# Every second expert unit's weighted rows added to a sum array in memory by indirect transfers

## The chip, the cores and the metric

One core of one Trainium2 chip. The metric is device microseconds of one execution of the whole program; the table below has the median of three runs and the one profiled execution.

## The reference, cut to what matters

A network of four layers over x of 4 x 1024 tokens with 128 features: attention A, a mixture-of-experts feed-forward layer (FFN), attention B, and the same FFN again with the same weights. The FFN is:

```python
    def _L0_ffn_ref(x, gate_w, w1, w2):
...
        k = int(EXPERT_CAP * t / NUM_EXPERTS)
        scores = jnp.einsum('ntd,de->nte', x, gate_w)
        probs = jax.nn.softmax(scores, axis=-1)
        probs = jnp.transpose(probs, (0, 2, 1))
        g, m = jax.lax.top_k(probs, k)
        xin = jax.vmap(lambda xb, mb: xb[mb])(x, m)
        h = jax.nn.gelu(jnp.einsum('nekd,edf->nekf', xin, w1))
        h = jnp.einsum('nekf,efd->nekd', h, w2)
        weighted = g[..., None] * h
        flat_idx = (m + jnp.arange(n, dtype=m.dtype)[:, None, None] * t).reshape(-1)
        out = jnp.zeros((n * t, d), dtype=jnp.float32).at[flat_idx].add(weighted.reshape(-1, d))
        out = out.reshape(n, t, d)
        return out.astype(jnp.bfloat16)
...
    x = x + _L0_ffn_ref(_layernorm(x, axis=-1), L0_ffn_gate_w, L0_ffn_w1, L0_ffn_w2)
```

Each of 8 experts takes, in each of 4 batches, the 256 tokens (k) with the largest probability for it, and adds its weighted rows of 128 back at the tokens' places. A token can be taken by several experts of a batch, or by none.

## The kernel before, in words

`build` runs attention A, `ffn`, attention B and `ffn` again. `ffn` has two stages, each a block with its own order of work on every engine: `ffn_route` (L557) normalizes x, computes the gates, stores rows of 136 numbers (128 features and 8 weights) to `xn` in memory from SP's queue, searches the 256 tokens of each expert on VectorE and leaves two lists, `idx` (row numbers in memory) and `token` (token numbers in the batch). `ffn_experts` (L863) then goes through 32 units, n = 8 b + u for batch b and expert u. CH is 2: a unit's 256 rows are two chunks of 128 partitions.

For each unit, GpSimd issues two indirect gathers (L906) of 128 rows each into one of XB = 6 buffers `xg`; the gather of unit n + 6 waits for unit n's `y_lo`, since the weights are read from `xg` until then. All products are made in fp16 high and low parts, three products each. TensorE runs, in iteration n: `down(n)` (24 products into psY, L937), `up(n + 2)` (12 products of 256 columns into psH, L926), `turn(n + 3)` (two transposes of gathered rows, L917), and `back(n)`: 32 products of 128 columns (L954), in which a matrix of zeros and ones, `place`, puts the unit's weighted rows y_hi and y_lo at their tokens and adds them up in the PSUM tiles psA over all 8 units of the batch. ScalarE runs `weigh(n)` (y_hi, L988), `gelu(n + 2)` (L981), `cast(n + 3)` (xg_hi, L976). VectorE runs `weigh_low(n)` (y_lo, L1028), `places(n + 1)` (L1021), `split_high(n + 2)` (hid_hi, L1011), `low(n + 3)` (xg_lo, L1006), `split_low(n + 2)` (hid_lo, L1015); behind unit 2 of the next batch comes `finish` (x plus the rounded sums, L1038, in the first FFN with statistics for the next layer, L172), and behind unit 7 comes `close` (psA rounded to bf16, L1047). Each queue runs in the order written. SP stores finished batches of x in the last FFN (L1078).

The two instructions of VectorE and TensorE that tie a batch's end to the next unit are

```python
        need(dve, s_back, 2 * ((b + 1) * E - 1) + h + 1)
        nc.vector.tensor_copy(flat(rounded[h][:]), psA[h][:]).then_inc(s_round, 1)
```

and, in `back`, the wait of the first unit of a batch for `s_round`.

## Time and profile before

| | |
|---|---|
| median of 3 runs | 1332.32 us (1327.09 to 1332.88) |
| profiled execution | 1330.69 us, of it the span 1328.8 us |
| TensorE busy | 960.7 us, 72% of the span |
| VectorE busy | 990.6 us, 75% |
| ScalarE busy | 657.9 us, 50% |
| GpSimd busy | 751.9 us, 57% |
| experts stages | about 237 to 410 us and 1158 to 1325 us of the span |

The profile is one execution. Its page gives each engine's busy time, the span in 40 slices with busy tenths and the granted clock of TensorE, the groups of instructions, and the DMA issues. Other views show the same execution as a timeline (start, duration, instruction, idle time before it and what ended that), as sums over a stretch, or as the chain of work that ended last. PE is TensorE, PEld its weight load, DVE VectorE, ACT ScalarE, POOL GpSimd, SP SyncE; a q behind the name is the engine's queue. L954 is line 954 of the kernel.

### The profile page before, as it was taken

What the parts mean: (1) busy time and instruction counts of PE and PEld (TensorE: products, weight loads), DVE (VectorE), ACT (ScalarE), POOL (GpSimd) and SP (SyncE); (2) the same over time, 40 slices, a digit from 0 to 9 for tenths busy, and PEclk for the clock granted to TensorE, in tenths of its full rate; (3) what the DMA queues carried; (4) which work ended last, traced back from release to release, by engine and by line L of the source; (5) the groups of instructions that cost most, each with busy time, mean ns of one, the idle gap of its engine ahead of it and who ended that gap; (6) DMA issues with size and microseconds to landing.
All of it is one profiled execution on the core that took longest, in us unless ns stands there. A gap on an engine that the chain in (4) does not pass through costs nothing. (4 is left out here: it accounts for less than half of the span.)

```text
span 1328.8 us, 27951 instructions
## 1 busy us (share of the span) xinstructions
PE 960.7 (72%) x10758; PEld 734.9 (55%) x10758; DVE 990.6 (75%) x2194; ACT 657.9 (50%) x1265; POOL 751.9 (57%) x406
## 2 busy tenths in 40 slices
PE   3656211699995688898888888888888840189997
PEld 1222110599884256565666666666656630089996
DVE  5588778478885277777887787787977958668786
ACT  2776310243331366676666666676666740044442
POOL 0455100544410898988989989889998300164440
PEclk9888555799997599999999999999999965599999
DMA  8000020111100198998999999999999912011111
GB/s 298 1 0 1 1 68 0 35 31 32 29 17 0 49 169 155 162 158 157 161 183 176 161 162 162 168 166 168 176 169 165 174 20 67 7 40 45 33 48 35
DMA packets 336275, 127.86 MB, mean 96 GB/s; under 512 B 309392, under 2 KB 326800, under 8 KB 335888
## 3 DMA queue, kind: packets, MB, share of 16 engines
q1 hardware_dynamic: 332048, 117.16, 48.4%
q0 software_dynamic: 4096, 8.92, 2.5%
q8 instruction: 87, 1.43, 0.4%
q14 instruction: 44, 0.36, 0.1%
HBM read 18.81 MB, written 6.55 MB: 19 GB/s over the span
## 5 line engine op out<-in xcount | busy, mean ns | idle before, releaser
L906 POOL DMA_INDIRECT xg<-xn,idx x128 | 139.9, 1093 | 262.2 <-DVE y_lo L1028 116.3
L1214 PE MATMUL psO<-v_hi,pT_hi 128*128 128x128 f16 x1152 | 202.2, 220 | 68.8 <-DMA pT_lo<-p_lo 67.1
L1229 DVE TENSOR_TENSOR p_lo<-psS,p_hi 128x1024 f16<-128x1024 f32 x144 | 176.0, 1222 | 79.5 <-ACT p_hi L1275 78.2
L1214 PE MATMUL psO<-v_hi,pT_lo 128*128 128x128 f16 x1152 | 202.0, 220 | 0.0
L1214 PE MATMUL psO<-v_lo,pT_hi 128*128 128x128 f16 x1152 | 201.8, 220 | 0.0
L1267 ACT ACTIVATE psS<-psS,nmax 128x1024 f32<-128x1024 f32 (+7 forms) x256 | 184.6, 725 | 8.9 <-DVE nmax L1222 8.8
L1222 DVE TENSOR_REDUCE nmax<-psS 128x1 f32<-128x1024 f32 (+7 forms) x256 | 180.6, 742 | 9.4 <-PE psS L1181 9.4
L1214 PEld LDWEIGHTS psO<-v_hi,pT_hi 128*128 128x128 f16 x1152 | 113.0, 98 | 89.8 <-DMA pT_lo<-p_lo 81.7
L1423 POOL TENSOR_TENSOR turned<-straight,cos 128x1024 f32<-128x1024 f32 x48 | 113.0, 2354 | 64.7 <-ACT straight L1283 64.6
L1275 ACT ACTIVATE p_hi<-psS 128x1024 f16<-128x1024 f32 x144 | 147.0, 1021 | 0.3
L1179 PE MATMUL psS<-qk_hi,qk_hi 128*128 128x512 f16 (+3 forms) x384 | 127.7, 333 | 11.1 <-DVE p_lo L1229 5.7
L1425 POOL TENSOR_TENSOR swapped<-swapped,sin 128x1024 f32<-128x1024 f32 x48 | 112.9, 2353 | 37.5 <-DMA swapped<-straight 37.5
L954 PE MATMUL psA<-y_hi,place 128*128 128x128 f16 x1024 | 121.8, 220 | 13.8 <-DVE y_lo L1028 12.7
L1179 PE MATMUL psS<-qk_lo,qk_hi 128*128 128x512 f16 (+3 forms) x384 | 127.4, 332 | 0.0
L1179 PE MATMUL psS<-qk_hi,qk_lo 128*128 128x512 f16 (+3 forms) x384 | 125.6, 331 | 0.0
L954 PE MATMUL psA<-y_lo,place 128*128 128x128 f16 x1024 | 121.2, 219 | 0.0
L1429 POOL TENSOR_TENSOR qk_hi<-turned,swapped 128x1024 f16<-128x1024 f32 x48 | 115.4, 2404 | 3.8
L1214 PEld LDWEIGHTS psO<-v_hi,pT_lo 128*128 128x128 f16 x1152 | 113.2, 98 | 0.0
L1214 PEld LDWEIGHTS psO<-v_lo,pT_hi 128*128 128x128 f16 x1152 | 113.2, 98 | 0.0
L1430 POOL TENSOR_TENSOR turned<-turned,swapped 128x1024 f32<-128x1024 f32 x48 | 112.9, 2352 | 0.0
L988 ACT ACTIVATE y_hi<-psY,xg 128x128 f16<-128x128 f32 x128 | 40.1, 364 | 143.5 <-PE psY L937 143.5
L954 PEld LDWEIGHTS psA<-y_hi,place 128*128 128x128 f16 x1024 | 98.6, 98 | 21.4 <-DVE y_lo L1028 18.3
(227 smaller groups left out, 2832.0 us busy)
## 6 DMA issues: line engine op xcount, KB each, us to landing
swapped<-straight SPq DMA_DIRECT2D x96, 256.0 KB, 3.9
xn<-xs SPq DMA_DIRECT2D x8, 544.0 KB, 5.6
w_raw<-in_w SPq DMA_DIRECT2D x2, 2048.0 KB, 10.4
pT_hi<-p_hi SPq DMA_TRANSPOSE x144, 3.9
pT_lo<-p_lo SPq DMA_TRANSPOSE x144, 3.4
x<-in_x SPq DMA_DIRECT2D x4, 512.0 KB, 5.4
xg<-xn,idx POOLq DMA_INDIRECT x128, 2.6
out<-x SPq DMA_DIRECT2D x4, 512.0 KB, 4.4
```

Of the source, the lines that this page charges most:

```text
L906: pool.indirect_dma_start(xg[n % XB][:, c, :], None, xn_dram, bass.IndirectOffsetOnAxis(ap=idx[:, c, n:n + 1], axis=0)).then_inc(s_xg[n % ...
L954: last = pe.matmul(psA[h][:, t * P:(t + 1) * P], place[n % 2][:, c, at:at + P], r[n % 2][:, c, :], start=(u == 0 and t == 0 and c == 0 and ...
L1179: pe.matmul(bank[:, base + c:base + end], l[r][1 + g][:, rows], rr[r][0][:, c:end], start=(i == 0), stop=(i == 2 and end < width))
L1214: last = pe.matmul(psO[:, z * P:(z + 1) * P], p[:, at + i, :], v[r][:, i, cols], start=(i == 0 and m == 0), stop=(i == q and m == 2))
L1222: last = nc.vector.reduce_max(nmax[:, u, z:z + 1], bank_of(u)[:, columns(at, q)], AX_X, negate=True)
L1229: nc.vector.tensor_tensor(p_lo[r][:], bank_of(u)[:], p_hi[r][:], ALU.subtract).then_inc(s_lo, 1)
L1267: last = nc.scalar.activation(tile, tile, ACT.Exp, bias=nmax[:, u, z:z + 1], scale=1.0, accum_out=rowsum[:, u, z:z + 1])
L1275: nc.scalar.activation(p_hi[r][:], bank_of(u)[:], ACT.Copy).then_inc(s_hi, 1)
L1423: nc.gpsimd.tensor_tensor(from_cos[:], straight[p % 2][:], w["cos"][:], ALU.mult).then_inc(s_pool, 1)
L1425: nc.gpsimd.tensor_tensor(from_sin[:], from_sin[:], w["sin"][:], ALU.mult).then_inc(s_pool, 1)
L1429: nc.gpsimd.tensor_tensor(hi[:], from_cos[:], from_sin[:], ALU.add).then_inc(s_pool, 1)
L1430: nc.gpsimd.tensor_tensor(from_cos[:], from_cos[:], from_sin[:], ALU.add).then_inc(s_pool, 1)
```

## The change

Of the 32 units the 15 even ones other than 30 (SENT) no longer go through `back`. ScalarE writes their weighted rows whole, in fp32, to one of two buffers `weighed` (`weigh_whole`), and GpSimd adds them with two indirect transfers per unit (`send`) to the rows `idx` of an array `sums` in memory. All adds issued earlier must have landed before a unit's adds are issued. The send of unit n stands in GpSimd's queue behind the gather of unit n + 6. The other 17 units go as before and keep their own count (`placed`). The sum array is cleared in the routing stage: GpSimd writes zeros into a tile and SP stores it four times. For each batch SP waits until all its adds have landed and until `rounded` of the batch before is written, and loads the batch's 512 KB of sums into an SBUF tile; `close` adds them to psA in the place of its copy. `close` moves behind unit 0 of the next batch and `finish` behind its unit 3. Cut to its core (`ffn` and `build` also pass the new array on):

```diff
         whole, coarse, fine = sb("whole", [P, T * ROWS]), sb("coarse", [P, T * ROWS], F16), sb("fine", [P, T * ROWS], F16)
         is_coarse, moved = (sb(n, [P, B, T * E, COARSE], F16) for n in ("is_coarse", "moved"))
         is_fine = sb("is_fine", [P, B, T * E, FINE], F16)
+        zeros = sb("zeros", [P, S])
         psT = [ps(f"psT{i}", [P, S]) for i in range(2)]
         psL, psC, psK = (ps(n, [P, 512]) for n in ("psL", "psC", "psK"))
...
         s_xT, s_xhi, s_xlo, s_lg, s_gate = sem("xT"), sem("x_hi"), sem("x_lo"), sem("logits"), sem("gate")
         s_xn, s_sub, s_exp, s_pairs, s_gates = sem("xn_dram"), sem("sub"), sem("exp"), sem("pairs"), sem("gates_in_rows")
         s_key, s_cnt, s_count = sem("key"), sem("cnt"), sem("count")
-        s_slot, s_back, s_moved, s_listed, s_token = sem("slot"), sem("slots_back"), sem("moved"), sem("listed"), sem("token")
+        s_slot, s_back, s_moved, s_listed = sem("slot"), sem("slots_back"), sem("moved"), sem("listed")
+        s_zeros, s_cleared = sem("zeros"), sem("sums_cleared")
         xn_tiles = xn_dram.rearrange("(t p) c -> p t c", p=P)
         rounds = net.steps_of // TRIES
...
@@ -622,11 +624,16 @@
         with nc.Block() as block:
             @block.sync
             def _(sp):
+                need(sp, s_zeros, 1)
+                for b in range(B):
+                    sp.dma_start(sum_dram.rearrange("(t p) c -> p t c", p=P)[:, b * T:(b + 1) * T, :],
+                                 zeros[:].rearrange("p (t c) -> p t c", t=T)).then_inc(s_cleared, 16)
                 need(sp, s_gates, B)
                 for b in range(B):
                     xs_done(sp, b)
                     sp.dma_start(xn_tiles[:, b * T:(b + 1) * T, :], xs[:, b * T:(b + 1) * T, :]).then_inc(s_xn, 16)
                 need(sp, s_xn, 16 * B)
+                need(sp, s_cleared, 16 * B)
             @block.tensor
             def _(pe):
...
@@ -687,6 +694,7 @@
             @block.gpsimd
             def _(pool):
+                nc.gpsimd.memset(zeros[:], 0.0).then_inc(s_zeros, 1)
                 need(pool, s_pairs, 1)
                 for b in range(B):
                     nc.gpsimd.tensor_scalar(xs[:, b * T:(b + 1) * T, P:ROW].rearrange("p (q h) e -> p q h e", h=HALVES),
...
     LOOK = 2
     XB = 6
     UNITS = B * E
     HALF_T = T // 2
+    SENT = frozenset(n for n in range(UNITS) if n % 2 == 0 and n != UNITS - 2)
+
+    def sent(n):
+
+        return sum(i in SENT for i in range(n))
+
+    def placed(n):
+
+        return n - sent(n)
+
     with ExitStack() as ctx:
         sb, ps, sem = net.makers(ctx)
         xg = [sb(f"xg{i}", [P, CH, ROW]) for i in range(XB)]
...
@@ -876,6 +894,8 @@
         y_hi, y_lo = ([sb(f"y_{n}{i}", [P, CH, P], F16) for i in range(2)] for n in ("hi", "lo"))
         place = [sb(f"place{i}", [P, CH, S], F16) for i in range(2)]
+        weighed = [sb(f"weighed{i}", [P, CH, P]) for i in range(2)]
+        sums = sb("sums", [P, T, P])
         rounded = [sb(f"rounded{i}", [P, HALF_T, P], BF16) for i in range(2)]
         psX = ps("psX", [P, 512])
         psH = [ps(f"psH{i}", [P, FC * CAP]) for i in range(2)]
...
@@ -885,11 +905,26 @@
         s_xT, s_xhi, s_xlo, s_h, s_gelu = sem("xg_T"), sem("xg_hi"), sem("xg_lo"), sem("h"), sem("gelu")
         s_hhi, s_hlo, s_y, s_yhi, s_ylo = sem("hid_hi"), sem("hid_lo"), sem("y"), sem("y_hi"), sem("y_lo")
         s_place, s_back, s_round, s_added, s_out = sem("place"), sem("rows_back"), sem("rounded"), sem("added"), sem("stored")
+        s_weighed, s_sums = sem("weighed"), sem("sums_loaded")
+        s_sent = [sem(f"sent{i}", swdge=True) for i in range(2)]
         def need(eng, s, n):
             if n > 0:
                 eng.wait_ge(s, ONE + n)
+
+        def y_taken(eng, n):
+
+            if n in SENT:
+                need(eng, s_weighed, CH * sent(n + 1))
+            elif n >= 0:
+                need(eng, s_ylo, placed(n + 1))
+
+        def all_sent(eng, k):
+
+            for i in range(2):
+                if (k + 1 - i) // 2:
+                    eng.wait_ge(s_sent[i], 16 * CH * ((k + 1 - i) // 2))
         def weight(n, c):
...
@@ -900,12 +935,22 @@
             @block.gpsimd
             def _(pool):
-                for n in range(UNITS):
-                    need(pool, s_ylo, n - XB + 1)
+                def send(n):
+                    k = sent(n)
+                    all_sent(pool, k)
                     for c in range(CH):
-                        pool.indirect_dma_start(xg[n % XB][:, c, :], None, xn_dram,
-                                                bass.IndirectOffsetOnAxis(ap=idx[:, c, n:n + 1], axis=0)
-                                                ).then_inc(s_xg[n % XB], 16)
+                        pool.indirect_dma_start(sum_dram, bass.IndirectOffsetOnAxis(ap=idx[:, c, n:n + 1], axis=0),
+                                                weighed[k % 2][:, c, :], None, compute_op=ALU.add).then_inc(s_sent[k % 2], 16)
+
+                for n in range(UNITS + XB):
+                    y_taken(pool, n - XB)
+                    if n < UNITS:
+                        for c in range(CH):
+                            pool.indirect_dma_start(xg[n % XB][:, c, :], None, xn_dram,
+                                                    bass.IndirectOffsetOnAxis(ap=idx[:, c, n:n + 1], axis=0)
+                                                    ).then_inc(s_xg[n % XB], 16)
+                    if n - XB in SENT:
+                        send(n - XB)
             @block.tensor
             def _(pe):
...
@@ -929,7 +974,7 @@
                 def down(n):
                     need(pe, s_hlo, n + 1)
-                    need(pe, s_ylo, n)
+                    y_taken(pe, n - 1)
                     for c in range(CH):
                         for f in range(FC):
                             col = (n % E * FC + f) * P
...
@@ -940,20 +985,21 @@
                     last.then_inc(s_y, 1)
                 def back(n):
-                    b, u = divmod(n, E)
-                    need(pe, s_ylo, n + 1)
-                    need(pe, s_place, n + 1)
+                    b, j = n // E, placed(n)
+                    first, last_one = j == placed(b * E), j + 1 == placed((b + 1) * E)
+                    need(pe, s_ylo, j + 1)
+                    need(pe, s_place, j + 1)
                     for h in range(2):
-                        if u == 0:
+                        if first:
                             need(pe, s_round, 2 * (b - 1) + h + 1)
                         for t in range(HALF_T):
                             at = (h * HALF_T + t) * P
                             for c in range(CH):
                                 for i, r in enumerate((y_hi, y_lo)):
-                                    last = pe.matmul(psA[h][:, t * P:(t + 1) * P], place[n % 2][:, c, at:at + P],
-                                                     r[n % 2][:, c, :], start=(u == 0 and t == 0 and c == 0 and i == 0),
-                                                     stop=(u == E - 1 and c == CH - 1 and i == 1), skip_group_check=True)
+                                    last = pe.matmul(psA[h][:, t * P:(t + 1) * P], place[j % 2][:, c, at:at + P],
+                                                     r[j % 2][:, c, :], start=(first and t == 0 and c == 0 and i == 0),
+                                                     stop=(last_one and c == CH - 1 and i == 1), skip_group_check=True)
                         last.then_inc(s_back, 1)
                 turn(0)
...
@@ -966,7 +1012,8 @@
                         up(n + LOOK)
                     if n + LOOK + 1 < UNITS:
                         turn(n + LOOK + 1)
-                    back(n)
+                    if n not in SENT:
+                        back(n)
             @block.scalar
             def _(act):
...
@@ -982,18 +1029,31 @@
                                          scale=1.0 / WS).then_inc(s_gelu, 1)
                 def weigh(n):
+                    j = placed(n)
                     need(act, s_y, n + 1)
-                    need(act, s_back, 2 * (n - 1))
+                    need(act, s_back, 2 * (j - 1))
                     for c in range(CH):
-                        nc.scalar.activation(y_hi[n % 2][:, c, :], psY[:, c * P:(c + 1) * P], ACT.Copy,
+                        nc.scalar.activation(y_hi[j % 2][:, c, :], psY[:, c * P:(c + 1) * P], ACT.Copy,
                                              scale=weight(n, c)).then_inc(s_yhi, 1)
+
+                def weigh_whole(n):
+                    k = sent(n)
+                    need(act, s_y, n + 1)
+                    if k >= 2:
+                        act.wait_ge(s_sent[k % 2], 16 * CH * (k // 2))
+                    for c in range(CH):
+                        nc.scalar.activation(weighed[k % 2][:, c, :], psY[:, c * P:(c + 1) * P], ACT.Copy,
+                                             scale=weight(n, c)).then_inc(s_weighed, 1)
                 cast(0)
                 for n in range(LOOK):
                     gelu(n)
                     cast(n + 1)
                 for n in range(UNITS):
-                    weigh(n)
+                    if n in SENT:
+                        weigh_whole(n)
+                    else:
+                        weigh(n)
                     if n + LOOK < UNITS:
                         gelu(n + LOOK)
                     if n + LOOK + 1 < UNITS:
...
@@ -1016,17 +1076,19 @@
                                             ALU.subtract).then_inc(s_hlo, 1)
                 def places(n):
-                    need(dve, s_back, 2 * (n - 1))
+                    j = placed(n)
+                    need(dve, s_back, 2 * (j - 1))
                     for c in range(CH):
-                        last = nc.vector.tensor_scalar(place[n % 2][:, c, :], w["iota"][:], token[:, c, n:n + 1],
+                        last = nc.vector.tensor_scalar(place[j % 2][:, c, :], w["iota"][:], token[:, c, n:n + 1],
                                                        None, op0=ALU.is_equal)
                     last.then_inc(s_place, 1)
                 def weigh_low(n):
-                    need(dve, s_yhi, CH * (n + 1))
+                    j = placed(n)
+                    need(dve, s_yhi, CH * (j + 1))
                     for c in range(CH):
-                        last = nc.vector.scalar_tensor_tensor(y_lo[n % 2][:, c, :], psY[:, c * P:(c + 1) * P],
-                                                              weight(n, c), y_hi[n % 2][:, c, :],
+                        last = nc.vector.scalar_tensor_tensor(y_lo[j % 2][:, c, :], psY[:, c * P:(c + 1) * P],
+                                                              weight(n, c), y_hi[j % 2][:, c, :],
                                                               ALU.mult, ALU.subtract)
                     last.then_inc(s_ylo, 1)
...
@@ -1042,20 +1104,22 @@
                 def close(b):
                     need(dve, s_added, 2 * b)
+                    need(dve, s_sums, 16 * (b + 1))
                     for h in range(2):
-                        need(dve, s_back, 2 * ((b + 1) * E - 1) + h + 1)
-                        nc.vector.tensor_copy(flat(rounded[h][:]), psA[h][:]).then_inc(s_round, 1)
+                        need(dve, s_back, 2 * (placed((b + 1) * E) - 1) + h + 1)
+                        nc.vector.tensor_tensor(flat(rounded[h][:]), psA[h][:], flat(sums[:, h * HALF_T:(h + 1) * HALF_T, :]),
+                                                ALU.add).then_inc(s_round, 1)
                 low(0)
                 for n in range(LOOK):
                     split_high(n)
                     low(n + 1)
                     split_low(n)
-                places(0)
                 for n in range(UNITS):
                     b, u = divmod(n, E)
-                    weigh_low(n)
-                    if n + 1 < UNITS:
+                    if n not in SENT:
+                        weigh_low(n)
+                    if n + 1 < UNITS and n + 1 not in SENT:
                         places(n + 1)
                     if n + LOOK < UNITS:
                         split_high(n + LOOK)
...
@@ -1063,19 +1127,31 @@
                         low(n + LOOK + 1)
                     if n + LOOK < UNITS:
                         split_low(n + LOOK)
-                    if b and u == 2:
+                    if b and u == 0:
+                        close(b - 1)
+                    if b and u == 3:
                         finish(b - 1)
-                    if u == E - 1:
-                        close(b)
+                close(B - 1)
                 finish(B - 1)
             @block.sync
             def _(sp):
+                sum_tiles = sum_dram.rearrange("(t p) c -> p t c", p=P)
+
+                def store(b):
+                    sp.wait_ge(s_added, ONE + 2 * b + 2)
+                    sp.dma_start(out.rearrange("(t p) c -> p t c", p=P)[:, b * T:(b + 1) * T, :],
+                                 net.x[:, b * T:(b + 1) * T, :]).then_inc(s_out, 16)
+
+                for b in range(B):
+                    all_sent(sp, sent((b + 1) * E))
+                    need(sp, s_round, 2 * b)
+                    sp.dma_start(sums[:], sum_tiles[:, b * T:(b + 1) * T, :]).then_inc(s_sums, 16)
+                    if b and out is not None:
+                        store(b - 1)
+                need(sp, s_sums, 16 * B)
                 if out is not None:
-                    out_tiles = out.rearrange("(t p) c -> p t c", p=P)
-                    for b in range(B):
-                        sp.wait_ge(s_added, ONE + 2 * b + 2)
-                        sp.dma_start(out_tiles[:, b * T:(b + 1) * T, :], net.x[:, b * T:(b + 1) * T, :]).then_inc(s_out, 16)
+                    store(B - 1)
                     sp.wait_ge(s_out, ONE + 16 * B)
```

## Rows read from the trace of the kernel before

**Rows 1.** The page: busy times; TensorE's busy tenths and granted clock in 40 slices.
```profile
PE 960.7 (72%) x10758; PEld 734.9 (55%) x10758; DVE 990.6 (75%) x2194; ACT 657.9 (50%) x1265; POOL 751.9 (57%) x406
...
PE   3656211699995688898888888888888840189997
...
PEclk9888555799997599999999999999999965599999
```

**Rows 2.** Busy time by stretch: stretch, length, each engine's busy time, clock, DMA share, GB/s.
```profile
1166.00:1186.00 20.00, 16.87 (x232) 15.43 (x231) 14.51 (x28) 8.37 (x16) 16.10 (x12) 0.98 0.15 42
1186.00:1324.00 138.00, 133.46 (x2000) 126.48 (x1997) 107.93 (x211) 52.95 (x111) 49.71 (x47) 1.00 0.14 37
```

**Rows 3.** The chain that ended last, one unit and the last products: start, us, what.
```profile
1181.33 1.34 PE psY L937 x24
1182.67 1.31 PE psH L926 x12
1183.98 0.22 PE psX L917 x2
1184.20 1.79 PE psA L954 x32
...
1321.15 1.97 PE psA L954 x32
```

**Rows 4.** Timeline of ScalarE, second experts stage: start, us, instruction, idle before it.
```profile
1184.01 1.02 ACT L981 ACTIVATE hid<-psH 128x1024 f32<-128x1024 f32 x1 [0.68 <-PE psH L926]
...
1201.36 0.63 ACT L988 ACTIVATE y_hi<-psY,xg 128x128 f16<-128x128 f32 x2 [2.06 <-PE psY L937]
```

**Rows 5.** Timeline of VectorE: one unit, and the end of batch 0.
```profile
1185.07 0.70 DVE L1011 CAST hid_hi<-hid 128x1024 f16<-128x1024 f32 x1 [0.31 <-ACT hid L981]
1185.68 0.42 DVE L1006 TENSOR_TENSOR xg_lo<-psX,xg_hi 128x256 f16<-128x256 f32 x1
1186.02 1.22 DVE L1015 TENSOR_TENSOR hid_lo<-hid,hid_hi 128x1024 f16<-128x1024 f32 x1
...
1206.68 0.61 DVE L1028 SCALAR_TENSOR_TENSOR y_lo<-psY,xg,y_hi 128x128 f16<-128x128 f32 x2 [0.80 <-ACT y_hi L988]
...
1210.46 1.28 DVE L1047 CAST rounded<-psA 128x512 bf16<-128x512 f32 x2
1211.66 0.60 DVE L1028 SCALAR_TENSOR_TENSOR y_lo<-psY,xg,y_hi 128x128 f16<-128x128 f32 x2
```

**Rows 6.** Timeline of VectorE in the first FFN, beside finish of batch 0.
```profile
302.01 0.61 DVE L1028 SCALAR_TENSOR_TENSOR y_lo<-psY,xg,y_hi 128x128 f16<-128x128 f32 x2 [0.80 <-ACT y_hi L988]
...
307.12 1.65 DVE L172 BATCH_NORM_STATS2 x_stats<-x 128x6 f32<-128x128 f32 x8
308.68 0.59 DVE L1028 SCALAR_TENSOR_TENSOR y_lo<-psY,xg,y_hi 128x128 f16<-128x128 f32 x2
```

**Rows 7.** Timeline of GpSimd, second routing and experts stages.
```profile
1095.02 1.72 POOL L692 TENSOR_SCALAR xs<-pairs 128x64 f32<-128x64 f32 x4 [54.47 <-DVEq L768]
1158.25 1.02 POOL L906 DMA_INDIRECT xg<-xn,idx  x1 [61.51 <-POOLq L107]
...
1167.14 1.19 POOL L906 DMA_INDIRECT xg<-xn,idx  x1 [0.30 <-issue]
...
1181.53 1.87 POOL L906 DMA_INDIRECT xg<-xn,idx  x1 [0.30 <-issue]
1184.24 0.95 POOL L906 DMA_INDIRECT xg<-xn,idx  x1 [0.85 <-DVE y_lo L1028]
```

**Rows 8.** Group of the gathers from 1080 to 1328 us: busy us, mean ns, idle before.
```profile
L906 POOL DMA_INDIRECT xg<-xn,idx x64 | 71.7, 1121 | 126.9 <-POOLq L107 61.5 <-DVE y_lo L1028 53.5 <-issue 11.9
```

**Rows 9.** The page's DMA issues: engine, operation, count, KB each, median us to landing.
```profile
xn<-xs SPq DMA_DIRECT2D x8, 544.0 KB, 5.6
...
xg<-xn,idx POOLq DMA_INDIRECT x128, 2.6
out<-x SPq DMA_DIRECT2D x4, 512.0 KB, 4.4
```

More of the change, by code:

```diff
@@ L543, in _, with ffn @@
                     weights_low(3 * b + 2)
-def ffn(net, xn_dram, out=None):
+def ffn(net, xn_dram, sum_dram, out=None):
     with ExitStack() as ctx:
@@ L552, in ffn, with ffn_route @@
         token = net.sb(ctx, "token", [P, CH, ROWS])
-        ffn_route(net, xn_dram, idx, token)
-        ffn_experts(net, xn_dram, idx, token, out)
-def ffn_route(net, xn_dram, idx, token):
+        ffn_route(net, xn_dram, sum_dram, idx, token)
+        ffn_experts(net, xn_dram, sum_dram, idx, token, out)
+def ffn_route(net, xn_dram, sum_dram, idx, token):
     nc, w = net.nc, net.w
@@ L860, in _, with ffn_experts @@
                 settle()
-def ffn_experts(net, xn_dram, idx, token, out):
+def ffn_experts(net, xn_dram, sum_dram, idx, token, out):
     nc, w = net.nc, net.w
@@ L1441, in build @@
         xn_dram = nc.dram_tensor("xn", (B * S, ROW), F32, kind="Internal").ap()
-        ffn(net, xn_dram)
+        sum_dram = nc.dram_tensor("sums", (B * S, P), F32, kind="Internal").ap()
+        ffn(net, xn_dram, sum_dram)
         attention_b(net)
-        ffn(net, xn_dram, out)
+        ffn(net, xn_dram, sum_dram, out)
 def kernel(**inputs):
```

## The prediction

> **What bounds the kernel now.** I read the page first, then the busy time of each engine over the experts stage of the second feed-forward layer (FFN), then the chain of waits through one of its units, then the timelines of ScalarE, VectorE and GpSimd beside that chain. The page shows TensorE at nine tenths and its clock at full in two stretches, the experts stages of the two FFNs; only these, and the routing ahead of them, are edited [rows 1]. In the second one, from 1186 to 1324 us, TensorE is busy 133.5 of 138 us, VectorE 107.9 and GpSimd 49.7 [rows 2]. The chain runs through TensorE alone: down 1.34, up 1.31, transpose 0.22, place products ("back") 1.79, so one unit takes 4.66 us and a pair 9.32 [rows 3]. The stage's last place products begin at 1321.15 and take 1.97, to 1323.12 [rows 3].
>
> **TensorE's gain at its largest.** 15 of 32 units (all even ones but unit 30) lose their 32 place products: 15 x 1.79 = 26.9 us in each FFN [rows 3]. The change can give that only if nothing else is late in a unit of 1.34 + 1.31 + 0.22 = 2.87 us. So I followed a pair with these rows.
>
> **What is late next inside a pair.** Put unit n (sent) at 1181.33, where its down products start. Its transpose ends at 1184.20 [rows 3] and down(n+1) then ends at 1185.54. up(n+3) needs the low part of its rows (xg_lo). ScalarE's gelu runs from 1184.01 for 1.02 us [rows 4]; VectorE does hid_hi at 1185.07, xg_lo from 1185.68 to 1186.10, hid_lo from 1186.02 to 1187.24 [rows 5]. Before, 1.79 us of place products covered this; now up(n+3) waits from 1185.54 to 1186.15, about 0.6 us. It ends at 1187.46 and the transpose at 1187.68. VectorE's y_lo of unit n+1 comes behind hid_lo, at about 1187.76, so the place products run from 1187.8 and end near 1189.7. The pair takes 1189.7 - 1181.3 = 8.4 us, not 9.32 - 1.79 = 7.53. What is left: 0.9 us for each of 15 pairs, 13.7 us per FFN. The two `place` builds and the two y_lo that a sent unit no longer needs fall into VectorE's idle time and are worth nothing by themselves; ScalarE's weighing is as long as before.
>
> **GpSimd's side.** One gather costs the queue 1.12 us on average in this stage [rows 8] and 0.30 to the next issue [rows 7]: g = 1.42. The spread has a cause that shows: the gather at 1184.24, clear of VectorE's long instructions, takes 0.95, the one at 1181.53, issued 0.2 us into a hid_lo, takes 1.87 [rows 7]. The ten from 1167.14 to 1183.40, back to back beside a busy VectorE, take 1.63 each with the gap [rows 7]. The scatter with add is not in the trace. Its bounds: no less than the cheapest gather, 0.95 + 0.30 = 1.25; above, twice the average's busy time plus the gap, 2.54, or, with VectorE in the way as well, 2 x 1.34 + 0.30, about 3.0 (1.34 from those ten). For each of the 128 rows it must also read the row it adds to. I take s = 1.9, half a gather's work more than a gather, since most of what is done (indices, one source, one target per row) is the same; the range keeps both ends.
>
> The Trainium skill (DMA: Bandwidth & Descriptors, "Anatomy of one DMA — SWDGE (gpsimd) path") calls descriptor generation small, so that many can be emitted before it costs; by that rule s would be a gather's 1.42, the cheap rival below. The trace speaks rather against it: the queue is held 0.95 us per gather with nothing in its way. The same skill (GPSIMD Engine Reference, "When to use GPSIMD") has one core write the read descriptors and another the write descriptors; with two reads per row an estimate by it is 2 x 0.95 + 0.30 = 2.2, which by the slope below would be 1356 us.
>
> A pair now asks GpSimd for 4g + 2s = 5.68 + 3.8 = 9.5 us, beside 8.4 on TensorE's chain: GpSimd is as long as the pair was before. Six row buffers let it lag about three units, so what counts is when its results are due, and that is the end of each batch.
>
> **The new wait at the end of a batch.** `close` of batch b now waits for the sum array's load, which waits for every add of the batch. In VectorE's queue it stands after split_low of the sent unit 8 (16, 24), and y_lo of unit 9, on which the place products wait, is queued behind it. Without a wait it would begin 5.9 us after that unit's down products start (1187.24 - 1181.33) [rows 3, 5]. Unit 6 is weighed at 1201.36 before [rows 4], so its down starts at 1199.99; some 3.2 us earlier after three pairs, and one pair later close is due at 1196.8 + 8.4 + 5.9 = 1211.1. GpSimd starts at 1158.25 [rows 7]. Up to the end of the sends of unit 6 it issues 26 gathers (units 0 to 12) and 8 adds without a pause: 1158.25 + 26 x 1.42 + 8 x 1.9 = 1210.4. The adds land: bounds 2.6 (the gather) and 5.6 (the 544 KB store to memory), I take 4.0. The 512 KB load follows: bounds 4.4 and 5.6, I take 5.0 [rows 9]. The sums are there at 1219.4 and VectorE waits 8 us.
>
> From there GpSimd sets the round. Between two such points it has 16g + 8s = 22.7 + 15.2 = 37.9 us of work, and it waits some 2.5 us itself, since gather 15 needs y_lo of unit 9, which was behind the close: 40.4 us (TensorE's chain alone would need 35 to 36). Third close: 1219.4 + 80.8 = 1300.2. Then close 1.4 (1.28 before [rows 5], and its issue) and y_lo 0.6, the place products 1.8, two pairs 16.8, units 30 and 31 with 9.32: 1330.1. The adds of unit 28 are then long in. Against 1323.1 that is **+7.0 us in the second FFN**.
>
> In the first FFN the same sum holds, but before it pays for `finish` with its statistics: from y_lo at 302.01 to the next at 308.68 is 6.67 us instead of 4.66, three times [rows 6], where the second FFN loses 4.98 - 4.66 = 0.3 beside close [rows 5] and as much beside finish. In the new order (unit 3, with a sent unit behind it) this hides in the round that GpSimd sets, a credit of 3 x 1.65 = 5: **+2.0**.
>
> The rest costs nothing: GpSimd's memset and the four stores of zeros lie at the start of the routing, where GpSimd is idle for 54 us ahead of the gates [rows 7]; if they delayed the xn stores it would be a few us. `close` with an add reads the same PSUM tile, in about the same 0.64 a half. SP stores the earlier batch after the load, with no one waiting. Send k waits for send k-1 on GpSimd's queue, and the gathers are queued behind it; four gathers (5.7 us) lie between, more than the 4.0 that I give the landing.
>
> **The sum.** The profiled execution takes 1330.7 (span 1328.8): 1330.7 + 7.0 + 2.0 = 1339.7. It lies 1.6 below the median of the runs, 1332.3, so I state 1341. By the price of an add: 8 of them stand ahead of the first close and 16 in the two rounds, so each FFN moves by 24 us for each us of s. The sign turns at 1.9 - 4.5/24 = 1.71 us per add.
>
> **Rivals.**
> (a) The add costs GpSimd what a gather costs (s = 1.42). With landing and load at their low bounds the sums are there at 1213.5, the round is 35.3, the stage ends at 1314.0 (-9) and the first FFN has about -12: 1311. With 4.0 and 5.0 for them it is 1323. For it: the same instruction, with the same count of rows. Against it: the second read. Chance 0.28, of which 0.22 faster.
> (b) The add is dear. s = 2.4: first sums 1223.4, round 42.4, end 1338.1, +15 and +10: 1357. s = 3.0: 1228.2, 47.2, 1352.5, +29 and +24: 1386. For it: nothing in the trace limits the descriptor work of an add to a gather's. It decides above 2.15. Chance 0.32, of which 0.12 above 1386.
> (c) TensorE's clock falls in the 8 us waits. The trace shows the lower level (1.2 GHz) where TensorE does next to nothing, tenths of 0 to 2, and the upper one in the stages that are full [rows 1]. Work at the lower level takes twice as long, so a few us after each of six waits, 10 to 15 in all: 1354. Chance 0.05.
> (d) TensorE's saved time arrives whole, 2 x 26.9: 1278. It needs the 0.6 us and both waits to vanish. Chance 0.02.
> The forecast, s between 1.65 and 2.15, has 0.33; 1332 to 1349.
>
> **How the numbers follow.** Faster or slower means by over 0.5% of the median (6.7 us), about what a measurement can tell from no change. Faster: 0.22 from (a), 0.02 from (d), 0.24. Same: 0.06 from (a), 0.12 from the forecast's lower half, 0.18. Slower: 0.21 + 0.32 + 0.05 = 0.58. The range goes from (a)'s low end to s = 3.0, 1311 to 1386; outside are (d), the best corner of (a) and the dearest of (b), 0.18. The forecast's own range is 1332 to 1349.
>
> **What would show it.** The scatters' rows on GpSimd: mean near 1.6 us busy; landing near 4. TensorE waits for xg_lo about 0.6 us once per pair, in pairs of 8.4 us where GpSimd is not late. VectorE waits at close for the load, three times 4 to 8 us per stage. GpSimd is busy over nine tenths between two closes. The prediction is wrong if GpSimd waits for y at most sends, if TensorE waits mainly for gathers instead of y_lo behind close, or if the pair is below 8 us.

## The result and the profile after

The changed kernel takes 1356.06 us (1354.06 to 1361.15) beside 1330.07 in the same comparison: 1.0202 times the time before, with an interval of 1.0161 to 1.0242. It is slower, as forecast, but by 26 us and not by 9; the time is inside the range and next to what the prediction gave for rival (b) at s = 2.4 (1357) and for rival (c), the fall of the clock (1354). The profiled execution has a span of 1355.5, 26.7 us above that of before.

I measure an experts stage from its first gather to its last close (1158.25 to 1322.33 before, 164.1 us). In the second FFN it grew to 178.4 (+14.3; forecast +7.0), in the first from 170.9 to 180.5 (+9.6; forecast +2.0). The other 2.8 us lie outside the stages. What lies outside takes 993.9 us before and 996.7 after, and in the thirteen profiles of the experiments, which don't edit it, between 987.9 and 999.6, so 2.8 us there mean nothing.

The page of the changed kernel: busy times, TensorE's busy tenths and clock; these answer to [rows 1]. TensorE's clock is no longer at full in the middle of the experts stages (slices 8 to 13 and 36 to 40; each is an average over 34 us).

```profile
PE 929.2 (69%) x9798; PEld 700.7 (52%) x9798; DVE 946.7 (70%) x2074; ACT 657.5 (49%) x1265; POOL 877.0 (65%) x468
...
PE   3656211768774688888888888888988630396777
...
PEclk9788555789887599999999999999999955598889
```

Its groups on GpSimd in the second stage, which answer to [rows 8]. A gather still costs 1.11 + 0.30 us. An add costs 1.98 + 0.30 = 2.28, not 1.9.

```profile
L949 POOL DMA_INDIRECT xg<-xn,idx x64 | 70.9, 1107 | 85.3 <-POOLq L107 62.3 <-issue 17.7 <-ACT weighed L1045 4.7
L942 POOL DMA_INDIRECT sums<-weighed,idx x30 | 59.5, 1984 | 15.3 <-issue 8.5 <-ACT weighed L1045 6.8
```

The mean has a clear part and a stretched one. These three are adds: one issued 0.17 us into a hid_lo of VectorE, two with no long instruction of VectorE running at their start.

```profile
1210.54 2.54 POOL L942 DMA_INDIRECT sums<-weighed,idx  x1 [0.30 <-issue]
...
1222.55 1.62 POOL L942 DMA_INDIRECT sums<-weighed,idx  x1 [0.30 <-issue]
...
1231.71 1.62 POOL L942 DMA_INDIRECT sums<-weighed,idx  x1 [0.30 <-issue]
```

VectorE's timeline: the three closes inside the stage and the last one, to be read beside close in [rows 5]. Each of the first three stands behind an idle time of 5 to 7 us. (The last two of these say "issue", but SP issues the loads of their batches at 1270.13 and 1312.05, 4.4 and 4.8 us ahead of them, so they wait for the load too.)

```profile
1231.84 1.29 DVE L1110 TENSOR_TENSOR rounded<-psA,sums 128x512 bf16<-128x512 f32 x2 [6.98 <-DMA sums<-sums]
...
1274.55 1.29 DVE L1110 TENSOR_TENSOR rounded<-psA,sums 128x512 bf16<-128x512 f32 x2 [4.79 <-issue]
...
1316.80 1.29 DVE L1110 TENSOR_TENSOR rounded<-psA,sums 128x512 bf16<-128x512 f32 x2 [5.18 <-issue]
...
1349.03 1.49 DVE L1110 TENSOR_TENSOR rounded<-psA,sums 128x512 bf16<-128x512 f32 x2 [1.26 <-PE psA L1000]
```

The first close comes 61.2 us after the first gather (1170.66), the rounds take 42.7 and 42.3 us, and 32.2 us are left to the last close. Between the first two closes GpSimd is busy 33.6 us in 24 transfers, which with 0.30 us to each issue make 40.8, and it stands idle 2.0 us more at the gather that waits for the weighing of unit 10:

```profile
1231.84:1274.55 42.71, 34.00 (x432) 31.48 (x432) 25.24 (x45) 15.38 (x32) 33.59 (x24) 0.90 0.31 54
...
1240.60 0.94 POOL L949 DMA_INDIRECT xg<-xn,idx  x1 [2.29 <-ACT weighed L1045]
```

What happens behind the third close is in the chain that ended last (start, us, what), beside [rows 3]:

```profile
1317.40 0.68 DVE rounded L1110
1318.08 0.53 DVE y_lo L1090 x2
1318.66 3.60 PE psA L1000 x32
1322.26 2.55 PE psY L982 x24
1324.81 1.32 PE psH L971 x12
```

The 32 place products take 3.60 us in place of 1.79, the 24 down products 2.55 in place of 1.34. The busy time by stretch, 8 us up to the first and the third close and 8 us from it, shows why (columns as in [rows 2]):

```profile
1223.84:1231.84 8.00, 1.65 (x14) 1.29 (x14) 1.02 (x1) 1.30 (x2) 6.17 (x7) 0.83 0.49 108
1231.84:1239.84 8.00, 6.13 (x60) 6.10 (x61) 4.67 (x9) 0.13 (x1) 5.55 (x4) 0.53 0.31 45
...
1308.80:1316.80 8.00, 2.77 (x34) 2.24 (x30) 2.21 (x4) 2.77 (x6) 6.48 (x6) 0.85 0.58 128
1316.80:1324.80 8.00, 6.14 (x58) 6.13 (x59) 4.72 (x9) 0.00 (x0) 5.21 (x4) 0.51 0.42 91
```

TensorE, waiting for y_lo behind close (8.2, 6.0 and 6.4 us in one piece at the three closes), was busy 1.65 and 2.77 of 8 us, and behind the close its granted clock is 0.53 and 0.51, nearly all at the lower level, 1.2 GHz; from 1240 to 1250 it is 1.00 again.

### The profile page after: what moved, and what is told of

It reads as the page before. It is cut to its first block and busy times, and to the rows that moved or that the text cites. A ratio compares the mean times of both kernels' runs of the same rounds, so it can differ in the third digit from the quotient of the medians.

```text
span 1355.5 us, 26017 instructions
## 1 busy us (share of the span) xinstructions
PE 929.2 (69%) x9798; PEld 700.7 (52%) x9798; DVE 946.7 (70%) x2074; ACT 657.5 (49%) x1265; POOL 877.0 (65%) x468
## 5 line engine op out<-in xcount | busy, mean ns | idle before, releaser
L949 POOL DMA_INDIRECT xg<-xn,idx x128 | 146.3, 1143 | 169.8 <-POOLq L107 123.7
L1298 DVE TENSOR_REDUCE nmax<-psS 128x1 f32<-128x1024 f32 (+7 forms) x256 | 180.5, 741 | 7.5 <-PE psS L1257 7.5
L942 POOL DMA_INDIRECT sums<-weighed,idx x60 | 117.0, 1950 | 28.6 <-issue 17.9
L1071 DVE CAST hid_hi<-hid 128x1024 f16<-128x1024 f32 x64 | 45.3, 708 | 98.7 <-ACT hid L1028 98.7
L1359 ACT ACTIVATE straight<-psP 128x512 f32<-128x512 f32 x96 | 57.4, 598 | 102.7 <-PE psP L1269 102.7
L1000 PE MATMUL psA<-y_hi,place 128*128 128x128 f16 x544 | 74.3, 236 | 47.2 <-DVE y_lo L1090 47.2
```

The lines of the kernel that those rows point to most:

```text
L942: pool.indirect_dma_start(sum_dram, bass.IndirectOffsetOnAxis(ap=idx[:, c, n:n + 1], axis=0), weighed[k % 2][:, c, :], None, compute_op=AL ...
L949: pool.indirect_dma_start(xg[n % XB][:, c, :], None, xn_dram, bass.IndirectOffsetOnAxis(ap=idx[:, c, n:n + 1], axis=0)).then_inc(s_xg[n % ...
L1298: last = nc.vector.reduce_max(nmax[:, u, z:z + 1], bank_of(u)[:, columns(at, q)], AX_X, negate=True)
```

## The experiments

My theory: three things together, GpSimd's price of an add, the wait at close, and the clock that falls in that wait. Rivals: the add alone, the place of the last add alone, or a pair that is not 8.4 us.

**Plain scatters.** The 60 adds only overwrite.

```diff
-        weighed[k % 2][:, c, :], None, compute_op=ALU.add).then_inc(s_sent[k % 2], 16)
+        weighed[k % 2][:, c, :], None).then_inc(s_sent[k % 2], 16)
```

> The changed kernel with its 60 adds made plain scatters of the same rows (the sums are then overwritten and not added up, so the output differs). Theory A (GpSimd's time per add sets the stage, and the surplus over a gather is the add's second read): the scatter falls from 1.98 us busy to 1.0 to 1.2, the round between two closes from 42 to 36 us, the span from 1355.5 to 1318 to 1325. Rival B (the surplus comes from VectorE's hold on the port or from the write to memory, not from the add): it stays at 1.8 to 2.0 us and the span within 4 us of 1355.

1339.09 us, 1.0074 (1.0044 to 1.0104); span 1337.7. GpSimd's groups in the second stage:

```profile
L949 POOL DMA_INDIRECT xg<-xn,idx x64 | 79.8, 1247 | 85.4 <-POOLq L107 62.2 <-issue 17.4 <-ACT weighed L1045 4.3
L942 POOL DMA_INDIRECT sums<-weighed,idx x30 | 39.8, 1327 | 17.3 <-ACT weighed L1045 8.8 <-issue 8.5
```

The add itself is what costs: 1.98 us fall to 1.33, so the rival (it stays at 1.8 to 2.0) is out. Clear of VectorE's long instructions the plain scatter takes 0.98 to 1.00, like a gather, the add 1.62. But the rounds only fell to 40.9 and 39.7 us, not to 36: the gathers now met hid_lo more often (1.25 for 1.11), closes were still waited for, 6.0, 4.4 and 3.1 us, and the clock fell behind them. The span missed the expected 1318 to 1325 by 13 us. GpSimd is still occupied for 39.3 and 37.2 us of these two rounds (busy 32.1 and 30.0, with the 0.30 to each issue): the longer gathers ate part of what the adds gave back. In the first FFN the rounds are 38.9 and 37.3.

**No transfers.** GpSimd issues gathers alone; the even units' rows are missing. ScalarE's wait for a free buffer `weighed` goes too.

```diff
-                    if n - XB in SENT:
-                        send(n - XB)
...
-                    all_sent(sp, sent((b + 1) * E))
+                    need(sp, s_weighed, CH * sent((b + 1) * E))
```

> The changed kernel without the adds themselves: GpSimd issues gathers alone, SP loads the (cleared) sums once ScalarE has written the weighed rows; the even units' rows are missing from the output. Theory A: GpSimd's queue is free again, no wait at close, pairs of 8.4 us with a wait of 0.6 us for xg_lo: the span is 1303 to 1310. Rival D (the prediction's 8.4 us pair is wrong and TensorE's saving arrives whole): 7.5 us pairs, 1280 to 1286.

1301.85 us in two runs, 0.9792 (0.974 to 0.9844). Rounds of 34.96 us: four pairs of 8.44, and 1.2 more in the one with close. TensorE's waits there name the cause:

```profile
PE psH L969 <- DVE xg_lo L1062: 11.1, 16, 1.8
```

0.7 us for each pair. This is the best that the change could have given with the engines' orders as they are: 28 us, not the 54 of the removed products.

**The new order, without transfers.** Around a sent unit ScalarE casts ahead of gelu; VectorE makes xg_lo first and the next y_lo ahead of hid_lo.

```diff
+                    if n in SENT:
+                        if n + LOOK + 1 < UNITS:
+                            cast(n + LOOK + 1)
                         gelu(n + LOOK)
...
+                    if n in SENT:
+                        if n + LOOK + 1 < UNITS:
+                            low(n + LOOK + 1)
                         split_high(n + LOOK)
...
+                        if n + 1 not in SENT:
+                            weigh_low(n + 1)
                         split_low(n + LOOK)
```

> As the run without transfers (even units' rows missing from the output), with the order around a sent unit changed: ScalarE casts the next rows (xg_hi) ahead of its gelu, VectorE makes xg_lo ahead of hid_hi and y_lo of the next unit ahead of hid_lo. If the 0.6 us wait for xg_lo and y_lo's place behind hid_lo are what keeps a pair at 8.4 us (theory A), a pair takes 7.5 to 7.7 us, the round between closes 31.5 to 32.5 and not 34.96 us, the span 1273 to 1283. If something else bounds the pair (VectorE's own load, the gathers), it stays above 8 us and the span above 1292.

One run of 1280.61 us, span 1278.8; rounds of 32.3 us, as expected. The pairs are bound by the order of work on VectorE and ScalarE, not by VectorE's load; both orders were changed at once, and which of them counts more was not tried. ScalarE's weighings stand 2.87 and 4.7 to 4.8 us apart, for 2.87 and 5.57 before the new order.

**TensorE kept busy.** 64 products whose results nobody reads, ahead of the place products of units 9, 17, 25.

```diff
+                    if n > E and n % E == 1:
+                        need(pe, s_gelu, n + 2)
+                        for i in range(64):
+                            pe.matmul(psH[(n + 1) % 2][:, 0:CAP], net.hi["w1"][:, 0:P], net.hi["w1"][:, 0:CAP], start=True, stop=True)
```

> The changed kernel with 64 products of 256 columns (6.9 us, results unused) put on TensorE ahead of the place products of units 9, 17 and 25, where it stands idle for close. Theory A with a clock term: the granted clock stays at 1.00 there, the 32 place products and 24 down products behind each close take 1.8 and 1.35 us and not 3.6 and 2.55; the tail loses 3.0 us and each round 0 to 2: 4 to 9 us faster than the changed kernel. Rival F (the clock's fall hides behind GpSimd as well): within 2 us of it.

1340.89 us, 1.0103 (1.0068 to 1.0137): 15 us faster than the changed kernel, where 4 to 9 were expected. The 8 us before and behind the first and third close:

```profile
1211.90:1219.90 8.00, 7.04 (x64) 6.32 (x65) 0.00 (x1) 1.26 (x2) 6.17 (x7) 1.00 0.51 108
1219.90:1227.90 8.00, 6.52 (x98) 5.96 (x95) 5.10 (x10) 1.93 (x4) 6.50 (x5) 1.00 0.29 45
...
1292.96:1300.96 8.00, 7.33 (x80) 6.54 (x78) 2.21 (x3) 3.00 (x6) 6.49 (x5) 1.00 0.56 121
1300.96:1308.96 8.00, 8.00 (x111) 7.60 (x109) 4.66 (x9) 1.49 (x3) 5.52 (x4) 1.00 0.44 100
```

The clock stays at 1.00, the closes are waited for no less (8.8, 5.1, 5.0 us), and the rounds are 40.4 and 40.7 us, the rest 30.0. In both rounds GpSimd now goes from issue to issue without a wait:

```profile
1219.90:1260.29 40.39, 36.24 (x479) 33.19 (x477) 25.24 (x44) 15.40 (x32) 33.07 (x25) 1.00 0.31 58
```

The second FFN's stage shrinks by 4.4 us and the first's by 5.0, 9.4 together. The profile is 8.7 us shorter outside the stages too (988.0 us for 996.7), where nothing was edited and profiles differ by as much as 12. So 9.4 us is what this run shows of the clock; the other 6 us of the medians have no known cause.

**16 in place of 64.**

> As the run with idle products on TensorE ahead of the place products behind each close, but 16 of them (1.7 us) in place of 64 (6.9 us): TensorE still stands idle 4 to 6 us. If the gain of 15 us there came from the clock, it falls here as in the changed kernel (0.50 to 0.57 behind each close) and nearly all of the gain is gone: 1351 to 1358. If it came from anything else that the products change (the added wait for gelu, their place in the queue), 1339 to 1345.

1347.86 us, 1.0127 (1.0086 to 1.0168), between the two and outside both expected ranges. TensorE is busy 3.3 to 4.9 of the 8 us, and behind the close the clock is 0.72, 0.57 and 0.79. By the stages the gain is 2.7 us (1.6 and 1.1), against 9.4 with 64 products; by the medians it is 8 against 15. It goes with the clock; that products stand there at all is worth little. Outside the stages this profile too has only 987.9 us.

**The adds ahead of the gathers.**

```diff
+                    if n - XB in SENT:
+                        send(n - XB)
                     if n < UNITS:
...
-                    if n - XB in SENT:
-                        send(n - XB)
```

> The changed kernel with each unit's two adds issued ahead of the two gathers of unit n + 6, not behind them, so that the last adds of a batch start 2.9 us sooner. If GpSimd's rate sets the rounds (theory A), only the first close of each FFN comes 3 us earlier and the rounds stay at 40 to 42.5 us: 1347 to 1353. If the place of the last add sets every close (rival), each of six closes gains 3 us, and the clock falls less: 1336 to 1341.

1336.75 us, 1.0023 (1.0003 to 1.0043): 19 us back by the order of two pairs of instructions in each sent unit (20 us by the stages of the profiles). The first close waits 2.2 us and not 7.0 and comes 56.3 us after the first gather, not 61.2; the rounds are 41.6 and 39.7. The time is the rival's (1336 to 1341), and both readings hold a part: the rounds stay near GpSimd's 41, but each close is waited for less (2.2, 4.2 and 2.8 us for 7.0, 4.8 and 5.2), and the clock behind it is 0.79, 0.64, 0.57 for 0.53, 0.64, 0.51. TensorE's long wait ahead of a close is now for the gathered rows, which stand behind the adds:

```profile
1215.09 0.44 PE L962 MATMUL psX<-ident,xg 128*128 128x128 f32 x2 [1.98 <-DMA xg<-xn,idx]
```

**Three early units.** `SENT` is the units with n % E in (0, 2, 4).

> The changed kernel with units 0, 2, 4 of each batch sent (12, not 15; unit 6 goes through TensorE), so the last add of a batch is issued a pair earlier. Theory A: GpSimd needs 16 x 1.42 + 6 x 2.28 = 36.4 us per batch and close waits for nothing or 1 us, batches of 36.5 to 38: 1322 to 1332. Rival E (only the place of the last add costs, not GpSimd's rate): batches at TensorE's 3 x 8.4 + 2 x 4.66 = 34.5 and 1.4 for close, about 1315 or less.

1314.90 us, 0.9892 (0.985 to 0.9935): faster than the kernel before. The time is the rival's (1315 or less) and the rounds are the theory's (36.5 to 38). No close waits, the clock is 1.00 in the 8 us on either side of each, and the rounds are 36.9 us:

```profile
1204.32 1.28 DVE L1110 TENSOR_TENSOR rounded<-psA,sums 128x512 bf16<-128x512 f32 x2
...
1241.18 1.28 DVE L1110 TENSOR_TENSOR rounded<-psA,sums 128x512 bf16<-128x512 f32 x2
...
1278.05 1.28 DVE L1110 TENSOR_TENSOR rounded<-psA,sums 128x512 bf16<-128x512 f32 x2
```

In the round from 1204 to 1241 GpSimd never waits longer than the 0.30 us of an issue, so its queue still sets it.

**Three late units,** n % E in (2, 4, 6), `places(0)` put back.

> Units 2, 4, 6 of each batch sent: as many adds as with units 0, 2, 4, but the last one is again a pair before close. GpSimd's work per batch is the same 36.4 us. Theory: close waits 1 to 4 us again, rounds of 37.5 to 40, 1322 to 1334, so that the place of the last add costs 8 to 19 us over the early three. Rival (only the number of adds counts): within 3 us of the early three's 1315.

1378.18 us, 1.0347 (1.0308 to 1.0385). A miss, 44 us above my upper end, and the clearest run of all: 63 us above the early three with the same number of adds. Now unit 8, the first of the next batch, is placed too. Its place products wait for close (TensorE waits 26.0 us in three waits for the rounded sums), down(9) is queued behind them, and a gather waits for y_lo of unit 9. The clock in the 8 us from each close is 0.68, 0.57 and 0.71, so these products are slow as well. GpSimd, which had the sends still to do, stands idle in each round:

```profile
1282.60 0.94 POOL L949 DMA_INDIRECT xg<-xn,idx  x1 [0.30 <-issue]
1292.61 0.94 POOL L949 DMA_INDIRECT xg<-xn,idx  x1 [9.07 <-DVE y_lo L1090]
```

The rounds are 46.1 and 46.5 us, 9.2 and 9.6 more than with the early three. The trace reads as a loop: last add, its landing, load, close, y_lo, gather, next adds. The end of the stage adds another 9.5 us (38.8 us behind the third close for 29.3), for another reason: unit 30 is sent here too, and the last close waits for its adds.

```profile
1369.35 1.29 DVE L1110 TENSOR_TENSOR rounded<-psA,sums 128x512 bf16<-128x512 f32 x2 [7.57 <-DMA sums<-sums]
```

**Two early units,** n % E in (0, 2).

> The changed kernel with units 0 and 2 of each batch sent (8 in all). GpSimd needs 16 x 1.42 + 4 x 2.25 = 31.7 us per batch, TensorE's chain 2 x 8.4 + 4 x 4.66 + 1.4 = 36.8. Theory A: the chain bounds, rounds of 36.5 to 37, no wait at close, 1313 to 1319, about the same as with three. Rival (GpSimd's rate is still what counts, each add costs the stage): two sends less per batch than with three give another 4 us per batch and under 1305.

1320.98 us, 0.994 (0.9916 to 0.9964). Rounds of 37.05 us, where the chain's sum gives 36.8; the total is 2 us above the expectation. The rival (under 1305) is out. With three sent the round is 36.87, GpSimd's 36.4: the third send pays 0.2 us in a round, and 1.3 behind the last of them (29.3 us to the last close for 30.6), in the second FFN. With two, GpSimd's time no longer counts.

**Two and three early units in the new order.**

> Units 0 and 2 of each batch sent, and the new order of ScalarE and VectorE around them. Theory A: each sent unit saves its whole 1.79 us, a batch takes 2 x 7.53 + 4 x 4.66 + 1.4 = 35.1 us, GpSimd's 31.7 stays below: 1300 to 1308, the fastest of all with a right output. Rival (the order is worth nothing with transfers on, since GpSimd sets the pace): within 3 us of the run with two units in the old order.

> Units 0, 2, 4 of each batch sent, with the new order. TensorE's chain would be 3 x 7.53 + 2 x 4.66 + 1.4 = 33.3 us per batch, GpSimd's work 16 x 1.42 + 6 x 2.25 = 36.2. Theory A (GpSimd's time for the adds bounds here): the round stays at 36 to 37 us as in the old order, 1310 to 1316. Rival (GpSimd has slack, the chain bounds): rounds of 33 to 34.5 us and 1296 to 1303.

1323.13 us, 0.9944 (0.9929 to 0.9959), and 1320.44, 0.9923 (0.9893 to 0.9953). Both miss their theory's range. Two had its rounds at 37.0 and 37.3, not at 35.1, nothing gained, as the rival had it; three had 40.2 and 36.4, where the theory's 36 to 37 held in the second alone. ScalarE's weighings of the two-unit kernel show where it went: the pair behind a close takes 2.87 + 6.47 us, TensorE waiting 1.7 us for the rounded sums, and the placed unit behind the second pair 5.71 in place of 4.98.

**Two early units, close behind unit 7 again,** in the old and in the new order.

```diff
-                    if b and u == 0:
-                        close(b - 1)
...
+                    if u == E - 1:
+                        close(b)
```

> Units 0 and 2 of each batch sent, old order of ScalarE and VectorE, and close put back behind unit 7 of its own batch, where it hides beside a placed unit. Rounds before were 37.94 us; the two pairs save 1.8 us and close costs 0.3 there and not 1.9: rounds of 35.5 to 36.3, GpSimd's 31.7 us below them: 1307 to 1315. If close's place is worth nothing, 1318 to 1323 as with two units and the late close.

> As the run before, with the new order around sent units. What is open: without transfers the new order took 2.7 us off each round, with two units sent and the late close nothing. If it was given back at close (the pair there took 6.47 + 2.87 us, with TensorE waiting 1.7 us for the rounded sums behind hid_lo), it pays now: rounds of 34 to 35 us, 1300 to 1307. If it was given back at the placed units behind the pair (5.7 us in place of 5.0), it pays half or less: 1307 to 1314.

1313.71 us, 0.9874 (0.9847 to 0.9901), with rounds of 35.7; and 1311.88, 0.9852 (0.9821 to 0.9884), with rounds of 35.0. These two and the three early units are 1.1 to 1.5% faster than the kernel before, and their intervals overlap. The two early units, and both kernels with the late close in the new order, are 0.6 to 0.8% faster, also clear of 1. The new order's VectorE timeline:

```profile
1201.41 1.28 DVE L1115 TENSOR_TENSOR rounded<-psA,sums 128x512 bf16<-128x512 f32 x2
...
1236.44 1.28 DVE L1115 TENSOR_TENSOR rounded<-psA,sums 128x512 bf16<-128x512 f32 x2
...
1271.47 1.28 DVE L1115 TENSOR_TENSOR rounded<-psA,sums 128x512 bf16<-128x512 f32 x2
```

So the reorder was lost at close in part (that pair's second step is now 4.77 us for 6.47) and in part behind the second pair, where the placed unit takes 5.87 us for 4.86 still. The timelines say what is late there. `finish` stands ahead of the next y_lo on VectorE:

```profile
1217.48 1.28 DVE L1105 TENSOR_TENSOR x<-x,rounded 128x512 f32<-128x512 f32 x2
1218.69 0.59 DVE L1095 SCALAR_TENSOR_TENSOR y_lo<-psY,xg,y_hi 128x128 f16<-128x128 f32 x2
```

This y_lo begins 1.9 us behind its y_hi (1216.81), in the old order 0.9 us (1220.55 and 1221.41): the unit comes sooner, `finish` doesn't, and the difference is the 1.0 us. Moving `finish` was not tried.

## Why the prediction was right and wrong

**Right.** The sign; and of the mechanism the pair, the wait at close and GpSimd as what sets the round. The pair: forecast 8.4 us with 0.6 us of waiting for xg_lo; ScalarE's weighings of the changed kernel stand 2.87 and 5.57 us apart (8.44):

```profile
1194.96 0.62 ACT L1045 ACTIVATE weighed<-psY,xg 128x128 f32<-128x128 f32 x2 [2.17 <-PE psY L982]
...
1197.83 0.62 ACT L1036 ACTIVATE y_hi<-psY,xg 128x128 f16<-128x128 f32 x2 [0.26 <-PE psY L982]
...
1203.40 0.62 ACT L1045 ACTIVATE weighed<-psY,xg 128x128 f32<-128x128 f32 x2 [2.17 <-PE psY L982]
```

The round without transfers is 34.96 us, where four forecast pairs and close give 35.0. The wait at close: forecast 8 us at the first, measured 7.0. The gather's 1.42: 1.41. GpSimd: with TensorE kept busy it goes through both rounds without a wait.

**Right by luck.** Two numbers agree because errors cancel, as the paragraphs below show: the first close, forecast 61.2 us behind the first gather (1219.4 - 1158.25) and measured 61.2; and the round, forecast 40.4 us and measured 40.4 and 40.7 with the clock held up. A third agreement is luck too: with the clock held up the kernel takes 1340.89 us, against the forecast's 1341, but in that profile the two stages are 14.5 us longer than before, not 9.0, and the rest of the span is 5.9 us shorter.

**Wrong: rival (c) was given 0.05 and left out of the forecast.** The step that failed is the one where I took the place products behind close at 1.8 us, as with the clock at full. The clock fell behind all three closes of the second stage: the place products take 3.60 us and the down products behind them 2.55, 3.0 us more in the chain, of which 2.2 reach the end of the stage (32.2 us behind the third close, 30.0 with the clock up), and 1.6 to 2.3 in each round, because the weighing of unit 10, for which GpSimd waits, is late by about as much. The price that I gave the rival, 10 to 15 us, was about right: 9.4 in the stages. What spoke for it stood in [rows 1]: every slice in which TensorE had tenths of 0 to 2 had the lower clock. I had worked out that it would stand idle for 8 us and did not carry this on to the products behind.

This is most of the miss and not all of it. The stages were to grow by 9.0 us and grew by 23.9; holding the clock up takes back 9.4 of the 14.9 too many, and 5.5 stay, 2.9 in the second FFN and 2.6 in the first. Of the 2.9, the first close has 1.7 (62.9 us behind the first gather), the two rounds 0.3 and the end of the stage 0.9. In that profile GpSimd reaches its first send 1.9 us later than in the changed kernel's (21.3 us behind the first gather for 19.3), since more of the opening gathers met a hid_lo. The rest stays open.

**Mis-sized: the price of an add.** s = 1.9 was too little; it is 2.28 (2.23 with the clock up), inside the bounds of 1.25 to 3.0 but above 2.15, where by the prediction's own division rival (b) decides. The forecast's figure comes out as that of an add with no long instruction of VectorE in its way, 1.62 + 0.30 = 1.92; the mean lies 0.36 us above it, lost beside VectorE (the sign to look for, near 1.6 us busy, was the clear add's; the mean is 1.98). What this error alone was worth the prediction states in two ways that don't agree: its slope of 24 us per us of s puts s = 2.28 at 1359, while its figures for (b) let GpSimd wait 0.5 us in a round and not 2.5, and so computed it comes to 1351.

**Mis-sized the other way: landing and load, and a wait in the round.** The last add ahead of the first close ends 3.5 us later behind the first gather than forecast (55.6 for 52.1 us), 2.9 of it by the eight adds. I counted 4.0 + 5.0 us from there. SP's queue shows the load issued at 1228.07, which is 3.6 us after the start of that add (1224.47; the page's median is 3.6), and close begins 3.8 us later. From the end of the add it is 5.5 us, 3.5 less than forecast, and that cancels the first. In a round GpSimd's work is 40.8 us (40.4 with the clock up) and not 37.9, but the 2.5 us in which I let it wait for y_lo behind close are gone, as the load is in sooner: the gather that waits for that y_lo starts at 1236.01 without a wait.

The Trainium skill (DMA: Bandwidth & Descriptors, "Anatomy of one DMA — SWDGE (gpsimd) path") calls descriptor generation small. The trace doesn't agree for these transfers: the clear add holds GpSimd 1.62 us and the plain scatter 0.98, and its queue sets the round. The Trainium skill's pair of descriptor cores (GPSIMD Engine Reference, "When to use GPSIMD") had given the estimate of 2.2, near the measured mean of 2.28; but the clear add is not twice the clear gather (1.62 against 1.9), and the rest of the mean is time lost beside VectorE, so this agreement is luck as well.

**The credit in the first FFN** is of the forecast size: its stage grew 4.7 us less than the second, against 5.0. That hiding `finish` is the cause was argued and not tested.

## What to carry to other kernels

A new wait has a price behind itself too: ask what TensorE does while it lasts, and look in the traces for what its clock did behind such waits before its next products are priced at full clock. Work moved to an engine that runs ahead must be done where its result isn't soon due: the same 24 adds in each stage make 63 us of difference by which units they belong to, about 18 of them at the ends of the stages, where unit 30 is sent too. And before a product's time is counted as won, put the neighbours' timelines beside the shorter unit; here the engines' order let half of it through.

## What the runs showed of the hardware

TensorE's granted clock fell behind single waits. In the changed kernel TensorE waits 8.2, 6.0 and 6.4 us at the three closes of the second stage, and the mean clock over the 8 us from each close is 0.53, 0.64 and 0.51. With the adds first it waits 2.0, 4.0 and 2.6 us for gathered rows, and the clock is 0.79, 0.64 and 0.57. With 64 unread products in the wait it is 1.00 each time, and with three early units, where TensorE waits 1.6 us at most behind the stage's start, it is 1.00 as well. These means don't follow the length of the wait in order.

At the lower level a product of 128 columns took 0.31 us in the profile for 0.22, but the spacing doubled, 32 in 3.60 us for 1.79.

An indirect add of 128 rows of 512 bytes holds GpSimd 1.62 us clear of VectorE's long instructions and 2.54 when it is issued about 0.17 us into a hid_lo, a plain scatter 0.98 and 1.95; making the scatters short made the mean gather longer (1.11 to 1.25 us), since more gathers then met hid_lo. Such an add lands 3.6 us after its issue (median), the plain scatter 2.5.
